# The last two tiles of a fused DLRM interaction and MLP kernel: layer 2 by halves, r_bottom products in advance, an earlier pack

**Profiler page.** One profiled execution on the slowest core, in us unless ns is written; L12 is line 12 of the kernel. 1 busy time (PEld: TensorE's weight loads), 2 busy tenths in 40 slices (PEclk: granted clock), 3 DMA queues, 4 the chain that ended last, 5 costly groups with the idle time before them and its releaser, 6 DMA issues.

```text
span 370.9 us, 13530 instructions
## 1 busy us (share of the span) xinstructions
PE 348.1 (94%) x6234; PEld 313.6 (85%) x6234; DVE 224.9 (61%) x189; ACT 127.8 (34%) x243; POOL 259.8 (70%) x272
## 2 busy tenths in 40 slices
PE   7977598799999999999999999999999999999985
PEld 5777498698899989898998979898999989897875
DVE  5388579791769717893568809774677838630120
ACT  3535402433224421534305431344314421543422
POOL 5788777777777777777777777777777777777000
PEclk9999989999999999999999999999999999999999
DMA  7966753212424133231423224141424242222000
GB/s 202 261 158 189 205 149 123 59 51 58 139 55 127 50 105 93 57 123 51 145 53 107 73 72 126 51 130 53 143 54 115 65 137 61 52 58 51 11 4 0
DMA packets 15735, 35.40 MB, mean 95 GB/s; under 512 B 6110, under 2 KB 7908, under 8 KB 15680
## 3 DMA queue, kind: packets, MB, share of 16 engines
q0 software_dynamic: 8448, 17.32, 17.7%
q1 hardware_dynamic: 7232, 17.23, 15.5%
HBM read 34.52 MB, written 0.01 MB: 93 GB/s over the span
## 4 chain that ended last, share of the span: by engine, by line
PE 73%; POOL 14%; issue 5%; ACT 3%; DMA 3%; DVE 1%; SPq 0%; ACTq 0%
PE look L320 18%; PE look L322 15%; POOL e L291 14%; PE gram L382 11%; PE ring L404 10%; PE ring L415 8%; PE ring L366 5%; PE ring L402 4%; DMA e<-table,idx 2%; ACT shared L615 2%; PE ring L391 1%; PE ring L426 1%; DVE oh L716 1%; DMA idx<-ids 1%; DVE shared L729 1%
## 5 line engine op out<-in xcount | busy, mean ns | idle before, releaser
L291 POOL DMA_INDIRECT e<-table,idx x264 | 259.0, 981 | 82.1 <-issue 77.7
L716 DVE TENSOR_SCALAR oh<-ids_b,row_of 125x1280 fp32r<-125x1280 int32 (+2 forms) x160 | 183.9, 1205 | 32.5 <-PE look L322 21.0
L320 PE MATMUL look<-oh,upper 125*128 125x256 f32 x544 | 142.9, 299 | 5.8 <-DVE oh L716 4.3
L322 PE MATMUL look<-oh,lower 125*128 125x256 f32 x544 | 134.0, 282 | 0.0
L320 PEld LDWEIGHTS look<-oh,upper 125*128 125x128 f32 x544 | 103.1, 189 | 8.2 <-issue 4.1
L322 PEld LDWEIGHTS look<-oh,lower 125*128 125x128 f32 x544 | 103.4, 190 | 0.0
L729 DVE STREAM_TRANSPOSE shared<-gram 128x864 f32<-128x864 f32 x16 | 30.8, 1924 | 91.8 <-PE gram L382 91.8
L583 ACT COPY eT<-ring 128x384 f32<-128x384 f32 (+2 forms) x80 | 47.4, 608 | 79.0 <-PE ring L366 79.0
L382 PEld LDWEIGHTS gram<-eT 128*32 128x32 f32 x4096 | 44.8, 110 | 15.8 <-issue 8.6
L382 PE MATMUL gram<-eT 128*32 128x27 f32 x4096 | 53.5, 196 | 1.7 <-issue 0.8
L404 PE MATMUL ring<-shared 126*128 126x256 f32 (+1 forms) x216 | 47.5, 355 | 0.0
(11 more groups left out here) (30 smaller groups left out, 139.0 us busy)
## 6 DMA issues: line engine op xcount, KB each, us to landing
ids_b<-ids_small SPq DMA_DIRECT2D x14, 640.0 KB, 4.7
shared<-table SPq DMA_DIRECT2D x10, 448.0 KB
e<-table,idx POOLq DMA_INDIRECT x264
bT<-bottom_t SPq DMA_DIRECT2D x8, 128.0 KB
shared<-w1z SPq DMA_DIRECT2D x1, 756.0 KB
shared<-table SPq DMA_DIRECT2D x10, 52.0 KB
shared<-w SPq DMA_DIRECT2D x1, 512.0 KB
shared<-w1r SPq DMA_DIRECT2D x1, 256.0 KB
```

Source lines behind the costliest of these rows:

```text
L291: nc.gpsimd.indirect_dma_start(out=e[:, t % 2, s, :], out_offset=None, in_=tables[s], in_offset=bass.IndirectOffsetOnAxis(ap=idx[:, t, s:s ...
L320: nc.tensor.matmul(dst, upper[:, BASE[j] + c, :], ones, start=c == 0 and a % 2 == 0, stop=False, skip_group_check=True)
L322: last = nc.tensor.matmul(dst, lower[:, BASE[j] + c, :], ones, start=False, stop=c == NC[j] - 1, skip_group_check=True)
L716: nc.vector.tensor_scalar(oh[:, slot(at):slot(at) + w, 0:NP], ids_at(i, s, w)[0:CH], row_of[:, c:c + 1], None, ALU.is_equal).then_inc(s_oh, 1)
```

**Starting point.**

| | before |
|---|---|
| median of three runs | 374.98 us |
| the three runs | 372.34, 374.98, 375.77 us |
| profiled execution: its own time | 372.69 us |
| profiled execution: span | 370.9 us |
| mean granted TensorE clock | 0.995 |
| PE busy | 348.1 us (94%) |
| ACT busy | 127.8 us (34%) |
| DVE busy | 224.9 us (61%) |
| chain that ended last | PE 73%, POOL 14%, issue 5%, ACT 3% |

**Reference program.**

```python
e = jnp.stack([tbl_0[ids[:, 0]], ..., tbl_25[ids[:, 25]]], axis=1)      # 2048 x 26 x 128
all_emb = jnp.concatenate([bottom_output[:, None, :], e], axis=1)        # 2048 x 27 x 128
gram = jnp.einsum('bfd,bgd->bfg', all_emb, all_emb)
z = gram[:, _TRIU_I, _TRIU_J]                                            # 351 pairs
h = jnp.concatenate([z, r_bottom_output], axis=1)                        # 2048 x 479
h = jnp.maximum(h @ W_top1 + b_top1, 0.0)                                # 512
h = jnp.maximum(h @ W_top2 + b_top2, 0.0)                                # 256
y = h @ W_top3                                                           # 2048 x 1, float32
```

**Change tried.** For the last two tiles, layer 2 goes by halves: first the products of layer 1's blocks 0 and 1 for both output blocks, which wait for the first pair of relus only, then those of blocks 2 and 3. The last tile's r_bottom products of layer 1 are made between the other tile's layer 2 and the z transposes, as an accumulation that stays open in PSUM, and `layer1_z` adds the z products to it. The z transposes now stand ahead of the other tile's layer 3, and write to a bank of `look` instead of one of the ring. On ScalarE the last pack moves ahead of the other tile's second relu, and the last `copy_z` ahead of its `copy_y`.

```diff
--- before.py
+++ after.py
@@ -101,8 +101,8 @@
         ORDER += [("y", i - 1)] * (i > 0) + [("z", 2 * i), ("t", a, 2), ("t", a, 3), ("z", 2 * i + 1), ("t", a, 4)]
         ORDER += [("h1", i, 0), ("t", b, 0), ("h1", i, 1), ("t", b, 1)] + [("t", b, 2)] * (i < LP - 1)
     ORDER += [("t", 2 * LP + 1, 2), ("h2", LP - 1), ("t", 2 * LP + 1, 3), ("z", 2 * LP), ("t", 2 * LP + 1, 4),
-              ("y", LP - 1), ("h1", LP, 0), ("h1", LP, 1), ("h2", LP), ("y", LP), ("z", 2 * LP + 1),
-              ("h1", LP + 1, 0), ("h1", LP + 1, 1), ("h2", LP + 1), ("y", LP + 1)]
+              ("y", LP - 1), ("h1", LP, 0), ("h1", LP, 1), ("h2", LP), ("h1", LP + 1, 0), ("h1", LP + 1, 1),
+              ("y", LP), ("h2", LP + 1), ("y", LP + 1)]
 
     ctx = ExitStack()
     with ctx:
@@ -186,6 +186,9 @@
         s_out = [sem(f"out_stored{k}") for k in range(2)]
 
         def bank(name):
+
+            if name == ("z", 2 * LP + 1):
+                return look[:, 0, :]
             return ring[ORDER.index(name) % RB]
 
         def copied(name):
@@ -296,7 +299,7 @@
         @block.tensor
         def _(pe):
             def take(name):
-                n = ORDER.index(name)
+                n = ORDER.index(name) if name in ORDER else 0
                 if n >= RB:
                     of, value = copied(ORDER[n - RB])
                     pe.wait_ge(of, value)
@@ -405,6 +408,36 @@
                                                 start=False, stop=m == KT - 1)
                 if 1 in halves:
                     last.then_inc(s_h1p, 1)
+
+            def layer1_bottom(n, samples):
+
+                for u in range(2):
+                    dst = take(("h1", n, u))
+                    for v in range(2):
+                        c = 2 * u + v
+                        nc.tensor.matmul(dst[:, v * NP:(v + 1) * NP][:, samples], w1rs[:, c * P:(c + 1) * P],
+                                         bT[:, LP % 2, samples], start=v == 0, stop=False, skip_group_check=True)
+
+            def layer1_z(n, u, samples):
+                for v in range(2):
+                    c = 2 * u + v
+                    for m in range(KT):
+                        last = nc.tensor.matmul(bank(("h1", n, u))[:, v * NP:(v + 1) * NP][:, samples],
+                                                w1zs[:, m, c * P:(c + 1) * P], zT[:, m, samples],
+                                                start=False, stop=m == KT - 1, skip_group_check=True)
+                last.then_inc(s_h1p, 1)
+
+            def layer2_halves(n, samples):
+
+                dst = take(("h2", n))
+                for u in range(2):
+                    pe.wait_ge(s_h1c, 2 * n + u + 1)
+                    for v in range(C2):
+                        for c in (2 * u, 2 * u + 1):
+                            last = nc.tensor.matmul(dst[:, v * NP:(v + 1) * NP][:, samples], w2s[:, c, v * P:(v + 1) * P],
+                                                    h1[:, c, samples], start=c == 0 and v == 0, stop=c == C1 - 1,
+                                                    skip_group_check=True)
+                last.then_inc(s_h2p, 1)
 
             def layer2(n, samples=slice(0, NP)):
                 dst = take(("h2", n))
@@ -542,13 +575,14 @@
             grams(2 * LP + 1, range(4, 6))
             layer1(LP, 1, LP, one, halves=[1])
             grams(2 * LP + 1, range(6, 8))
-            layer2(LP, one)
+            layer2_halves(LP, one)
+            layer1_bottom(LP + 1, two)
+            z_transposes(2 * LP + 1)
             layer3(LP, one)
-            z_transposes(2 * LP + 1)
             pe.wait_ge(s_zc, 2 * LP + 2)
-            layer1(LP + 1, 0, LP, two)
-            layer1(LP + 1, 1, LP, two)
-            layer2(LP + 1, two)
+            layer1_z(LP + 1, 0, two)
+            layer1_z(LP + 1, 1, two)
+            layer2_halves(LP + 1, two)
             layer3(LP + 1, two)
 
         @block.scalar
@@ -690,10 +724,10 @@
             copy_y(LP - 1)
             relu1(LP, 0, one)
             relu1(LP, 1, one)
+            pack(2 * LP + 1)
             relu2(LP, one)
-            pack(2 * LP + 1)
+            copy_z(2 * LP + 1)
             copy_y(LP, one)
-            copy_z(2 * LP + 1)
             relu1(LP + 1, 0, two)
             relu1(LP + 1, 1, two)
             relu2(LP + 1, two)
```

**After the run.** New time over old: 0.9897, so faster.

| | before | after |
|---|---|---|
| median (18 runs each) | 374.14 us | 369.95 us |
| profiled execution: its own time / span | 372.69 / 370.9 us | 369.37 / 367.5 us |
| mean granted TensorE clock in it | 0.995 | 0.991 |
| time after / time before | | 0.9897, 95% interval 0.9862 to 0.9931 |

A ratio of 0.9897 is 1.03% faster, 3.9 us of 374.14 us, and its interval goes from 2.6 to 5.2 us. The two medians lie 4.19 us apart; the ratio is not the quotient of these two, and it leaves out the executions in a slower state of the chip. The forecast was 372.0 us in a range from 369.6 to 373.8 us, and a gain of 2.4 to 2.7 us.

A forecast was written before the change was run, and what follows sets the result against it. One serial chain after the last gram block (transpose, pack, transposes, three layers with relu waits) bounds the tail; 0.6, 0.9 to 1.0 and 0.9 to 1.0 us sum to 2.4 to 2.7 us, giving 372.0 us, between 369.6 and 373.8.

The forecast's parts named there:

- Layer 2 by halves: Last tile's layer 2: its first half, about 0.9 us, covers the last pair of relus, worth 0.9 to 1.0 us.
- r_bottom products in advance: Last tile's layer 1: r_bottom products (0.49 and 3 x 0.22 us) leave it, worth 0.9 to 1.0 us after fill.
- The start of the last tile: After the last gram transpose: early pack and z transposes start layer 1 at about 360.05 instead of 360.69 us, 0.6 us.
- layer 2 of the tile before the last: Other tile's layer 2: ends near 358.1 us; halving it saves under 0.2 us, mostly hidden behind the transpose.
- the z transposes: Last tile, after the r_bottom products: start at about 359.0 instead of 359.64 us and take 0.49 us.
- The sum: Whole tail: the gains of the last tile's start, layer 1 and layer 2 come to 2.4 to 2.7 us, 0.7%.
- The way to the other side: Late tail instruction fetch in a new layout, or spread covering the gain: about 376 us; slower by over 1% 0.03.

**Why the prediction was right in direction and size, and where a step of it missed.**

**Main cause of the outcome.** The kernel is faster because the serial chain behind the last gram block is shorter at three places: the last tile's layer 1 starts 0.90 us earlier, layer 1 itself is 0.90 us shorter as its r_bottom products are made in an earlier wait, and layer 2 ends 0.94 us sooner after layer 1 as its first half covers the relus. That is 2.74 us of the tail, by which the time from the start of VectorE's last gram transpose to the start of the last copy of y is meant. It went from 12.60 to 9.86 us, and from 12.52 to 9.85 us in second executions of either kernel. The amount of work is nearly the same: TensorE is busy for 347.5 us instead of 348.1 us.

**Layer 2 by halves: right.** Its first half was to cover the last pair of relus, worth 0.9 to 1.0 us. From layer 1's end to layer 2's end the last tile took 2.89 us before and 1.95 us after, 0.94 us less. With the last tile's layer 2 made whole again, alone, that stretch took 2.89 us again and the tail grew by 0.94 us.

**r_bottom products in advance: right, but not free of a price.** They were to take 0.9 to 1.0 us out of layer 1. Layer 1 took 3.85 us before and 2.95 us after. With the products back in layer 1, alone, it took 3.84 us, and the tail grew by 0.81 us. The remaining 0.07 us are their price: in the changed kernel TensorE is still making them when the pack has ended, at 357.99 us, and gets to the z transposes at 358.33 us.

**The start of the last tile: the step that missed.** It was to come 0.64 us earlier (at 360.05 instead of 360.69 us) and came 0.90 us earlier (3.66 us instead of 4.56 us after the start of the last gram transpose). Two terms were mis-sized. The first is layer 2 of the tile before the last. The prediction let it end near 358.1 us, where the trace of before has 358.23 us, which gave 0.13 us away; and it held that halving it "saves under 0.2 us, mostly hidden behind the transpose". By its own working, though, the z transposes waited for TensorE's products, ready at 359.0 us, and not for the pack, ready at 358.6 us, so nothing would have hidden it. In the changed kernel the products do end last, 0.34 us behind the pack, and this layer 2 ends 0.23 us earlier against the gram transpose (1.87 us after its start instead of 2.10 us), 0.10 us more than the 0.13 us. Of the 0.23 us, 0.18 us are its earlier start, as it no longer waits for a relu. That share is read from the two traces; it was not tried alone. The second term is the z transposes, which now follow the products without a stop and lie on the chain with 0.34 us, where 0.49 us had been carried over from before. 0.10 and 0.15 us make up the difference of 0.26 us but for rounding. The Trainium skill, "TensorE: Matmul & The Clock Gate", section "Step-by-step: what each phase is for", says that the drain of one matmul overlaps the fill of the next, and that an isolated matmul can't hide its drain. The traces agree in that the same three z transposes take 0.34 us behind other full-width matmuls and 0.56 us behind a stop. Behind the narrow matmuls of layer 3, where there is no stop either, they take 0.49 us; the cause of that stays open.

**The parts lean on one another.** The pack 0.49 us, the products 0.81 us, the place of the z transposes 0.81 us and the last tile's halves 0.94 us, each undone alone, add up to 3.05 us, more than the 2.74 us of the whole change. The z transposes need both the pack and a free TensorE. With the pack early but layer 3 still ahead of the transposes, layer 3 itself waits for the relu that the pack has pushed back. Three parts were never undone alone: the halves of the other tile's layer 2, the last `copy_z` ahead of `copy_y`, and the bank of `look` for the z transposes. What each is worth isn't shown.

**The size of the whole.** The sum was 2.4 to 2.7 us and the tail gave 2.74 us, but the timed gain was 1.03% (3.9 us, interval 2.6 to 5.2 us) and, in a second comparison, 0.9% (interval 0.49% to 1.3%, or 1.8 to 4.9 us). Both intervals hold the tail's 2.74 us. The excess isn't shown to be the change's. The programs are the same ahead of the tail, and the start of the last gram transpose there lies at 356.13 and 358.36 us in two traces of the kernel before, at 355.56 and 357.81 us in two of the changed kernel. The kernel before, timed against itself, came out 0.6% faster, with an interval (0.9896 to 0.9985) that doesn't hold 1. So a comparison here can be off by 2 us with the same program on both sides. Executions of the second comparison at the same mean granted clock lie closer to the tail: 2.99 us apart at 0.994 to 0.995 and 3.15 us apart at 0.985 to 0.986, while the kernel before, compared with itself in this way, is 0.42 us apart. What is left over the 2.74 us is no more than that. But 6 of 12 executions of the changed kernel and only 5 of 17 of the kernel before had a mean clock of 0.994 or more, and whether the change has a part in this or chance alone stays open.

**The forecast time and its chances.** The forecast of 372.0 us lies 2.05 us above the measured median: 0.84 us are the fall of the unchanged kernel's own median from 374.98 us (3 executions) to 374.14 us (18), and 1.21 us the difference between the 4.19 us that the two medians lie apart and the 2.98 us from 374.98 us down to the forecast. That the measured 369.95 us still lies in the range, 0.35 us from its lower end, owes as much to the width of the range as to the sum. The prediction gave 0.69 to a gain of under 1% and 0.28 to one of over 1%; with 1.03% the less likely one came, by a margin far inside the interval of 0.69% to 1.38%.

**The way to the other side.** As the strongest way to a slower kernel the prediction named that the instructions of the tail come late in a program laid out anew, or that the spread between executions covers the gain. The first was not seen: in its tail the chain has no longer wait for issue (at most 0.14 us) than before (at most 0.20 us), and its tails repeat to 0.01 us. The spread, over 2 us in a trace's start of the tail, didn't cover the gain in the medians.

**What to carry to other kernels.**

At a kernel's end, where one tile's layers follow one another, split each consumer so that its first half needs only the first half of what the producer's epilogue makes, and move products that depend on nothing late into the wait for what is late; count what ends last afterwards, as a transpose or a matmul row that used to hide in the wait may now be the chain. Moving a small step ahead of another on one engine helps only if the other engine's list doesn't still put something that needs the delayed step in front. Read such a gain from the tail of two traces put on one event, since a few tenths of a per cent are smaller than what one program differs from itself.

**What the runs showed of the hardware.**

- A stop costs more than the work waited for. With the last tile's layer 2 whole, 0.86 us lie between the end of layer 1 and the start of layer 2 though the two relus take 0.64 us (0.08 us to ScalarE's start, 0.14 us back to TensorE's). And the first matmul behind a stop takes longer: in layer 1 of the kernel before 0.49 us where the next ones of its kind take 0.22 us.
- One part of the spread between executions of one program is made early. In a window of 10 us from 40 us on, where the DMA engines were fully busy (their share is 0.96 to 1.03), TensorE waited 5.0 us for one gather in one execution of the unchanged kernel and at most 0.2 us in the first 70 us of another. In the windows of 10 us each from 40 us (start to end, PE, PEld, DVE, ACT and POOL busy, PEclk, DMA share, GB/s) the unchanged kernel's first trace has

```profile
40.00:50.00 10.00, 5.75 (x149) 4.92 (x148) 6.71 (x5) 2.50 (x4) 7.56 (x9) 0.83 0.96 269
50.00:60.00 10.00, 9.72 (x195) 9.14 (x195) 7.80 (x6) 1.81 (x4) 7.56 (x9) 1.00 0.24 62
```

  and its second trace

```profile
40.00:50.00 10.00, 2.13 (x68) 1.66 (x68) 2.28 (x2) 2.14 (x3) 7.87 (x8) 0.72 1.03 271
50.00:60.00 10.00, 9.19 (x232) 8.53 (x233) 7.66 (x6) 0.00 (x0) 7.57 (x9) 0.77 0.22 58
```

  TensorE was busy for 2.13 us instead of 5.75 us in the first window, and in the next one its mean granted clock was 0.77 instead of 1.00, that is, in part at the lower of its levels (1.2 against 2.4 GHz). At the first gram transpose the second trace was 4.56 us behind (58.82 against 54.26 us), at the last one 2.23 us: it made up half on the way.
